# Rows of ones for the keys: by DMA from a small tile in place of GpSimd memsets

**Trace summary.** The page is one execution under the profiler, slowest core; times in us unless marked ns, Lnnn a source line. Parts: engine busy times, 40 slices in busy tenths (PEclk is TensorE's granted clock), DMA queues, the critical chain, the costliest instruction groups (busy, mean ns, idle before and its releaser), DMA issues.

```text
span 297.2 us, 5789 instructions; the slowest of 8 cores (292.1 to 297.2 us)
## 1 busy us (share of the span) xinstructions
PE 265.9 (89%) x2260; PEld 199.7 (67%) x2260; DVE 178.7 (60%) x449; ACT 136.0 (46%) x289; POOL 49.6 (17%) x85
## 2 busy tenths in 40 slices
PE   7499999994799999999899959998879989999793
PEld 7378888783686788876688846754435545556582
DVE  2617757379857669887548792379998751000323
ACT  2366318750224772226641154633316467777421
POOL 4012000079400033000160310520011111000000
PEclk9989999999599999999999996999999999999999
DMA  6980000259500208600039701257000000000001
GB/s 115 336 201 23 1 0 12 62 138 162 99 0 1 71 32 166 121 2 1 1 85 188 128 0 37 93 103 127 0 2 2 3 2 2 2 2 2 0 3 35
DMA packets 12043, 17.56 MB, mean 59 GB/s; under 512 B 2864, under 2 KB 10800, under 8 KB 11632
## 3 DMA queue, kind: packets, MB, share of 16 engines
q1 hardware_dynamic: 12016, 17.19, 26.5%
HBM read 13.38 MB, written 3.80 MB: 58 GB/s over the span
## 4 chain that ended last, share of the span: by engine, by line
PE 71%; DVE 21%; ACT 3%; DMA 2%; issue 2%; SPq 1%; DVEq 0%; ACTq 0%
PE ps L1033 27%; PE ps L1094 20%; PE ps L1208 8%; DVE mxp L975 6%; PE ps L1193 5%; DVE xn L867 5%; DVE ps L880 4%; PE ps L1025 3%; DMA raw_u<-in_up_w 2%; PE ps L1189 2%; PE ps L1152 2%; PE ps L1164 1%; DVE Q L987 1%; PE ps L1229 1%; DVE xT L875 1%
## 5 line engine op out<-in xcount | busy, mean ns | idle before, releaser
L799 ACT ACTIVATE pr<-ps 128x512 f32<-128x512 f32 (+3 forms) x96 | 46.9, 494 | 35.7 <-PE ps L1193 33.5
L1094 PE MATMUL ps<-wd,hT 128*128 128x256 f32 x256 | 60.9, 388 | 0.0
L1033 PE MATMUL ps<-xT,wall 128*128 128x512 f32 x192 | 51.9, 421 | 3.3 <-DVE xT L875 2.7
L1094 PEld LDWEIGHTS ps<-wd,hT 128*128 128x128 f32 x256 | 48.9, 196 | 6.2
L1033 PEld LDWEIGHTS ps<-xT,wall 128*128 128x128 f32 x192 | 37.0, 195 | 11.7 <-issue 2.9
L880 DVE CUSTOM_DVE_ANT_0 ps<-ps,mask 128x512 f32<-128x512 f32 (+1 forms) x48 | 41.3, 879 | 2.1 <-PE ps L1164 2.0
L1208 PE MATMUL ps<-pr,V 128*17 128x128 f32 (+6 forms) x768 | 34.8, 256 | 1.2 <-ACT sums L806 1.1
L1193 PE MATMUL ps<-Q,K 128*128 128x128 bf16 (+6 forms) x384 | 33.7, 210 | 1.1 <-DVE Q L987 1.1
L1193 PEld LDWEIGHTS ps<-Q,K 128*128 128x128 bf16 x384 | 22.4, 100 | 9.7 <-issue 2.3
L733 ACT ACTIVATE relu<-ps 128x512 f32<-128x512 f32 x32 | 19.1, 598 | 17.2 <-PE ps L1033 16.9
L1033 PE MATMUL ps<-wall,xT 128*128 128x264 f32 (+1 forms) x132 | 25.6, 333 | 0.0
(11 more groups left out here) (101 smaller groups left out, 345.2 us busy)
## 6 DMA issues: line engine op xcount, KB each, us to landing
k_parts_d<-parts SPq DMA_DIRECT2D x8, 384.0 KB, 4.2
K<-k_parts_d SPq DMA_DIRECT2D x4, 768.0 KB, 8.2
K<-k_parts_d SPq DMA_DIRECT2D x4, 512.0 KB, 10.5
raw_u<-in_up_w SPq DMA_DIRECT2D x2, 512.0 KB, 7.2
wd<-in_down_w SPq DMA_DIRECT2D x1, 1024.0 KB, 10.1
x<-in_x SPq DMA_DIRECT2D x2, 512.0 KB, 7.7
K<-k_parts_d SPq DMA_DIRECT2D x4, 256.0 KB, 12.1
Q<-q_parts_d SPq DMA_DIRECT2D x12, 64.0 KB, 3.3
```

Of the source, the lines that this page charges most:

```text
L799: nc.scalar.activation(pr[:, e % NPR, :, q0:P], ps[:, bank_of(event), :].rearrange("p (j q) -> p j q", j=G)[:, :, q0:P], ACT.Exp, scale=SC ...
L1033: mm = nc.tensor.matmul(dst, lhs(a, k), rhs(b, k), start=(n == 0), stop=(n == 3 * len(chunks) - 1))
L1094: mm = nc.tensor.matmul(ps[:, bank_of(ring), 0:D], hid[:, i, P * j:P * j + P], wd[:, i, :], start=(i == 0), stop=(i == IC - 1))
```

**Timings so far.**

- time, median of 3 runs (lowest to highest): 314.14 us (299.38 to 314.27)
- the profiled execution's own time: 298.98 us
- its span (slowest core; all cores 292.1 to 297.2): 297.2 us
- PE busy: 265.9 us (89%)
- DVE busy: 178.7 us (60%)
- ACT busy: 136.0 us (46%)
- POOL busy: 49.6 us (17%)
- DMA queue of the kernel: 17.19 MB, 26.5% of 16 engines
- chain that ended last: PE 71%, DVE 21%, of which DVE xn L867 5%

**Task.**

```
x = x + 0.5 * ffn(layernorm(x))          # x: 2048 x 256, float32
x = x + attn(layernorm(x))
x = x + 0.5 * ffn(layernorm(x))

ffn(n):  h = relu(n @ up_w)**2                        # 256 -> 1024
         y = h @ down_w + (n @ expert_weight) * sum(top2(n @ gate_w))
         layernorm(y) * gamma + beta
attn(n): 16 heads of width 16, causal softmax(Q K^T / 4) V, then Wo
```

**Modification.** The memsets of ones leave GpSimd's program. VectorE fills a tile of 32 partitions by 1 KB with ones at the start. SyncE issues one DMA for each chunk's keys that reads this tile once for each of the 16 heads and writes 32 partitions by 16 KB (512 KB): three of them at the event `turn b 0 0` in the second chunk's pass, the fourth ahead of the last chunk's store of key parts. The matmuls that read the keys wait for a semaphore of each chunk.

```diff
+        ones = at("ones", 206.8125, [P - PARTS, CH], BF16)
+        ones_loaded = [sem(f"ones_loaded{c}") for c in range(NC)]
...
+            def ones_rows(c):
+                sp.dma_start(K[c][PARTS:], ones[:].rearrange("r (a s) -> r a s", a=1).broadcast_to([P - PARTS, H, CH])).then_inc(ones_loaded[c], 16)
+
             for event in ORDER:
                 kind, *what = event
-                if kind == "rows" and what[0] == "b":
+                if event == ("turn", "b", 0, 0):
+                    sp.wait_ge(ones_ready, 1)
+                    sp.wait_ge(w_hi, SPLIT_FFN + 3)
+                    sp.wait_ge(w_lo, SPLIT_FFN + 3)
+                    for c in range(NC - 1):
+                        ones_rows(c)
+                elif kind == "rows" and what[0] == "b":
...
                         if c == 3:
                             sp.wait_ge(y_done, NT)
+                            ones_rows(c)
...
-            def ones_rows(c):
-                rows = K[c][PARTS:].rearrange("r h s -> r (h s)").bitcast(mybir.dt.uint32)
-                nc.gpsimd.memset(rows, 0x3F803F80).then_inc(ones_ready, 1)
-                gp.wait_ge(ones_ready, c + 1)
...
-                elif kind == "v" and what == [NC - 1, 1]:
-                    gp.wait_ge(y_done, NT)
-                    gp.wait_ge(part_l, KC * NC)
-                    gp.wait_ge(m_parts_ready, NG)
-                    ones_rows(NC - 1)
-                elif kind == "v" and what[0] == 0 and what[1]:
-                    gp.wait_ge(w_hi, SPLIT_FFN + 3)
-                    gp.wait_ge(w_lo, SPLIT_FFN + 3)
-                    gp.wait_ge(part_l, KC)
-                    ones_rows(what[1] - 1)
...
             nc.vector.memset(eps_t[:], EPS).then_inc(eps_ready, 1)
+            nc.vector.memset(ones[:], 1.0).then_inc(ones_ready, 1)
...
-                        pe.wait_ge(ones_ready, s + 1)          # max0
+                        pe.wait_ge(ones_loaded[s], 16)
-                            pe.wait_ge(ones_ready, c + 1)      # max1
+                            pe.wait_ge(ones_loaded[c], 16)
-                        pe.wait_ge(ones_ready, kt // TC + 1)   # scores
+                        pe.wait_ge(ones_loaded[kt // TC], 16)
```

**Effect.** The edit saved 2.8% of the run time.

| | before | after |
|---|---|---|
| time, median | 307.1 us (4 runs, 299.38 to 314.27) | 291.67 us (4 runs, 291.24 to 292.21) |
| ratio after to before | | 0.972, 95% interval 0.970 to 0.975 |
| the profiled execution's own time, its span | 298.98, 297.2 us | 292.02, 290.0 us |
| spans of the cores | 292.1 to 297.2 us | 285.5 to 290.0 us |
| POOL busy | 49.6 us | 35.5 us |

Of the two that are left of the kernel before, at 299.38 and 300.05 us, 2.8% is 8.3 us.

What follows compares the result with a forecast made beforehand. TensorE was taken as held up by VectorE around 64 to 76 us. From the profiled 298.98 us, 8.3 us saved less 2 to 3 given back, net about 5.7, gave 293.3 us, range 290 to 298.

Steps and rivals of the forecast that it cites:

- held TensorE at 64 to 76 us: TensorE, 64 to 76 us: three GpSimd memsets stretch four VectorE normalisations to over 11 us, so the transpose waits 5.40 us.
- 5.4 us of wait and 2.9 us of lowered clock: TensorE's transpose wait and the next 14 us at clock 0.79: both go, 8.3 us saved.
- the fourth memset, near 191 us: GpSimd's memset at 191 us: it held up nothing on TensorE, so nothing was counted for it.
- the normalisations would end within 1.4 us: Next chunk's four normalisations on VectorE: they end near 66.5, ahead of the 70.5 at which TensorE asks.
- The failed step: 1.5 MB of added DMA ahead of the key stack's loads: delay 1 or 2 us, or 5 at the lower rate.
- I take the middle: Between a key-stack delay of 1 or 2 us and a new TensorE wait of about 4: 2 to 3 us given back.
- the stall alone: TensorE's wait around 64 to 76 us and the clock loss after it: 5.4 + 2.9 = 8.3 us.
- The fear behind the lower figure: First row-maximum matmul, now near 82.7: key stack's slack shrinks from 10 us to about 1.5, so delay makes TensorE wait.

**Why the prediction was wrong in its size.**

The prediction was 293.3 us, 5.7 us under the profiled execution of the kernel before; the changed kernel took 291.67 us. The main cause of the gain of 8.3 to 8.8 us is that three GpSimd memsets of 3.5 us each no longer hold the four VectorE normalisations that feed TensorE's next transposes. With only these three memsets put back, and everything else of the change kept, the kernel took 300.4 us, against 300.45 before and 291.67 after the change.

- That the memsets, and not VectorE's own work, held TensorE at 64 to 76 us: right. One normalisation took 3.68 us beside a memset and 0.41 alone. The Trainium skill, "SBUF — State Buffer", section "Who interferes with whom", says that VectorE and GpSimd share one of VectorE's two port pairs, that tensor_scalar can take it in its 2-port modes and that one side then blocks for the other's whole instruction. By that, the durations here agree: a normalisation that meets a memset lasts as long as the memset.
- That it was worth 5.4 us of wait and 2.9 us of lowered clock, 8.3 in all: right for the core it was read from. From the stretch's first query product to the first row-maximum matmul the median of the cores went from 34.6 to 26.5 us, 8.1 us less, with no wait and a granted clock of 1.00 in place of 0.79. On three of the eight cores before, the same wait of 5.4 us had cost 1.7 us of clock and not 2.9.
- That the fourth memset, near 191 us, cost nothing: right. Without it, and with the other three back, the ratio to the kernel before was 0.999.
- That the normalisations would end within 1.4 us: they took 2.7, as GpSimd's additions of beta now lie over three of them (0.87 us each). They were still done before TensorE asked, so this cost nothing.
- The failed step: that the added DMAs, ahead of the key stack's transfers on the same queue, would delay the key stack and make TensorE wait anew ("I take the middle: 2 to 3 us given back"). Nothing was given back. The forecast took the rate of the ones between the key loads' 161 GB/s and two thirds of it, 107, for the 32 partitions, and let them run until 65 to 70. They ran at 190 GB/s and were through near 64, counted from the same point of the stretch (near 66 on the core traced after, where the stretch starts 2.2 us later). The query parts' store landed in 3.4 us and not 1.9, but the key stack's loads were issued no later in the stretch than before (11.6 us after its start, before 12.5) and landed in 12.0 us (before 11.8). With chunk 0's ones by memset and so a third of this early DMA gone, the kernel took 291.58 us, the same as with all of it.

So the saving was put at 5.7 us where 8.3 to 8.8 came. The time was forecast only 1.6 us too high, and that is in part luck: the saving was taken off one execution at 298.98 us, 1.5 us under the kernel's median of 300.45 in the experiments. A change of over 2% was given a chance of 0.45 only, though the stall alone, read from the trace, was worth 2.8%. The range held the time. The fear behind the lower figure had a true part: as the first row-maximum matmul now comes earlier, the key stack's slack shrank from 10 us to 2, near the 1.5 of the forecast.

Scaling a DMA's rate with the number of partitions was the larger part of the error: without it, by the forecast's own working, the key stack came 1 or 2 us late, about the slack that it had. The Trainium skill, "SBUF — State Buffer", section "Door 1: The DMA port swizzle (why `[64,N]` ≈ `[32,N]`)", says that the ports reached depend on certain bits of the partition number, and that 32 adjacent partitions reach 8 of the 16 ports, as many as 64 do. By its 27.2 GB/s for each port an estimate for 32 partitions is 218 GB/s; the measured 190 is near that and far from the 107 of the forecast. No run here changed the number of partitions, so what sets the 190 is not shown.

**What to carry to other kernels.**

When a VectorE operation of a fixed shape shows one duration everywhere but in one stretch, look at what GpSimd runs in just that stretch, instruction by instruction. The price here was one GpSimd instruction for each such VectorE instruction, so a few long GpSimd instructions held VectorE far more than as many short ones: four normalisations took over 11 us beside three memsets and one addition, and 2.7 beside additions alone. What it costs the kernel is only what runs past the moment at which TensorE asks, plus the clock that the wait loses: one memset cost nothing, two cost 4.3 us and three 8.7. Moving the three memsets 3 us later on GpSimd, with a DMA for the fourth chunk alone, brought most of the gain (293.29 us), so try another place before another engine. For a DMA that is added, don't scale a measured rate with the number of partitions, and count a delay only for what runs past the moment at which the next transfer on the path is issued.

**What the runs showed of the hardware.**

- A VectorE tensor_scalar of 128x256 float32, SBUF to SBUF, takes 0.41 us alone, up to 0.88 beside a GpSimd addition of 0.72 us, and 3.68 beside a GpSimd memset of 3.54 us, on all 8 cores.
- Beside the same memsets an addition of PSUM and SBUF took 0.43 us, batch-norm statistics 0.43, and a scalar_tensor_tensor with two inputs in SBUF 0.48, the same as without them. The Trainium skill, "SBUF — State Buffer", section "Who interferes with whom", says that an operation with two SBUF inputs contends with a GpSimd instruction that reads SBUF and not with one that only writes it; a memset only writes, and these rows agree.
- After a wait of 5.4 us TensorE's granted clock was 0.79 over 14 us on the slowest core (2.9 us lost) and 0.88 over 14 us on three others (1.7 us lost). After one of 2.54 us it was 0.89 over 16 us on the slowest core and one more (1.8 us lost), and 1.00 on the other six. The same idle time did not cost every core the same.
- Three DMAs from 32 partitions of SBUF to 32 others, in pieces of 1 KB, ran at 190 GB/s together.
